# Eight expert tiles between the steps of the last chunk's layer norm and routing

**Profiler page.** One profiled execution on the slowest core, in us unless ns is written; L12 is line 12 of the kernel. 1 busy time (PEld: TensorE's weight loads), 2 busy tenths in 40 slices (PEclk: granted clock), 3 DMA queues, 4 the chain that ended last, 5 costly groups with the idle time before them and its releaser, 6 DMA issues.

```text
span 934.4 us, 17792 instructions
## 1 busy us (share of the span) xinstructions
PE 708.9 (76%) x5348; PEld 457.7 (49%) x5349; DVE 583.8 (62%) x1124; ACT 469.7 (50%) x789; POOL 491.0 (53%) x426
## 2 busy tenths in 40 slices
PE   2244668777858779586786408999999999999993
PEld 1111123232413324132232306888888888888882
DVE  6897879688697976879777542555543333333330
ACT  3233346655455564454643206777765555555550
POOL 3376678755878776787777440223332222233222
PEclk8555578785877867787697657999999999999997
DMA  6999401001111110111001112555553233223311
GB/s 216 302 294 296 114 14 55 24 1 46 46 63 41 38 61 29 63 47 41 17 17 51 55 58 75 137 137 139 150 108 52 48 51 54 46 46 51 51 23 22
DMA packets 63985, 74.30 MB, mean 80 GB/s; under 512 B 5896, under 2 KB 57647, under 8 KB 63665
## 3 DMA queue, kind: packets, MB, share of 16 engines
q1 hardware_dynamic: 51632, 57.90, 21.3%
q0 software_dynamic: 12288, 15.58, 9.7%
HBM read 31.44 MB, written 43.52 MB: 80 GB/s over the span
## 4 chain that ended last, share of the span: by engine, by line
PE 59%; DVE 18%; issue 9%; ACT 8%; DMA 2%; POOL 2%; SPq 0%; POOLq 0%; ACTq 0%; DVEq 0%
PE bank L1687 6%; PE ybank L1564 6%; PE bank L1689 6%; PE bank L1688 6%; DVE weights L1152 5%; PE pre L1575 4%; PE pre L1703 4%; PE pre L1702 4%; PE pre L1704 4%; PE bank L1506 2%; PE ybank L1702 2%; PE ybank L1704 2%; PE ybank L1703 2%; ACT arena L804 2%; PE misc L1671 1%
## 5 line engine op out<-in xcount | busy, mean ns | idle before, releaser
L726 POOL DMA_INDIRECT out<-arena x64 | 103.1, 1611 | 267.8 <-DVE arena L1423 238.5
L687 POOL TENSOR_TENSOR weights<-weights,arena 128x512 f32<-128x512 f32 x128 | 175.5, 1372 | 48.8 <-DVE weights L1158 33.3
L1404 DVE SCALAR_TENSOR_TENSOR arena<-arena 128x512 f16<-128x512 f32 x128 | 88.5, 692 | 98.0 <-ACT arena L912 97.7
L1687 PE MATMUL bank<-arena,weights 128*128 128x256 f16 x512 | 141.1, 276 | 3.4 <-ACT arena L902 3.4
L1688 PE MATMUL bank<-arena,weights 128*128 128x256 f16 x512 | 140.7, 275 | 0.0
L1689 PE MATMUL bank<-arena,weights 128*128 128x256 f16 x512 | 140.2, 274 | 0.0
L908 ACT ACTIVATE arena<-bank 128x512 f32<-128x512 f32 x128 | 76.5, 598 | 122.9 <-PE bank L1689 118.5
L1152 DVE TENSOR_TENSOR_SCAN weights<-arena,bank 128x512 f32<-128x512 f32 x58 | 70.3, 1213 | 67.9 <-issue 39.3
L804 ACT ACTIVATE arena<-bank 128x504 f32<-128x504 f32 x100 | 59.0, 590 | 105.5 <-PE bank L1506 102.6
L1564 PE MATMUL ybank<-weights,sel 128*32 128x512 f32 x512 | 98.5, 856 | 4.0 <-POOL weights L687 4.0
L1506 PE MATMUL bank<-arena 64*128 64x256 f16 x256 | 60.6, 326 | 50.2 <-ACT arena L804 15.6
(11 more groups left out here) (265 smaller groups left out, 1615.4 us busy)
## 6 DMA issues: line engine op xcount, KB each, us to landing
dispatch_rows<-weights SPq DMA_DIRECT2D x18, 1192.5 KB, 16.1
arena<-in_w SPq DMA_DIRECT2D x64, 256.0 KB, 3.9
arena<-dispatch_rows SPq DMA_DIRECT2D x33, 265.0 KB, 2.9
out<-rows SPq DMA_DIRECT2D x8, 512.0 KB, 3.4
weights<-in_a_log SPq DMA_DIRECT2D x1, 2048.0 KB, 10.7
weights<-level_scratch SPq DMA_DIRECT2D x1, 1024.0 KB, 5.7
out<-arena POOLq DMA_INDIRECT x64, 3.8
weights<-in_w_inT SPq DMA_DIRECT2D x2, 256.0 KB, 2.9
```

The source lines that it names most:

```text
L687: g.tensor_tensor(pair, pair, c_sb[c % 2].unsqueeze(1).to_broadcast([P, 2, PAIRS]), ALU.mult).then_inc(odd_p, 1)
L726: g.indirect_dma_start(out=out, out_offset=bass.IndirectOffsetOnAxis(tok_i[s][:, k:k + 1], 0), in_=y_sb[s][:, k, :], in_offset=None, compu ...
L1687: mm(o, wh, x_T[s][:, 0, c, :], start=(c == 0), stop=False)
```

**Old kernel.**

- time, median of 3 runs: 937.14 us (934.03 to 939.94)
- profiled execution, its own time: 936.17 us
- span of the profile: 934.4 us
- TensorE busy: 708.9 us (76%)
- VectorE busy: 583.8 us (62%)
- ScalarE busy: 469.7 us (50%)
- GpSimd busy: 491.0 us (53%)

**Computes.**

```python
h = level_emb[levels(x)] * 0.15                         # 4096 x 256
h = h + attn(layernorm(h))       # scan over 128 positions, 256 channels x 16 states, then a layer norm
x2 = layernorm(h)
logits = x2 @ router_w.T                                # 8 experts
top_v, top_i = top_k(softmax(logits), 2)                # renormalised to gates
# per expert and rank: first C = 1280 tokens by position (cumsum of one-hots), later ones dropped
hid = gelu(expert_in @ w1[e])                           # 256 -> 1024
y = hid @ w2[e]                                         # 1024 -> 256
out = h + sum_k gate_k * y[token, k]
```

**Change tried.** Eight tiles (`E_TILES`), taken from those tiles of the first four experts that chunks 0 to 4 (`E_CHUNK = 4`) have filled, get a list of their own, made in small steps during chunk 7. Their rows are loaded when the last scan inputs have been expanded, and the instructions of tiles 0 to 4 are put between the slots of the two rounds after the last chunk; the barrier `scan_phase_over` is gone. The list of the other tiles begins at tile 8. Early tiles use two PSUM banks for the first product and one for the second. Four experts' weights instead of three are split during the scan, five pieces a chunk instead of four, and the split of later experts begins two tiles later. Buffers are laid out anew so that the tiles' buffers don't overlap what the last chunk still reads.

```diff
-        FIRST_LATE = 3
-        LATE_PER_STEP = 4
+        FIRST_LATE = 4
+        LATE_PER_STEP, LATE_STEP = 4, 2
+        E_TILES, E_CHUNK = 8, 4
...
+        def h_bank(i, b):
+            return bank[1 + b % 2] if isinstance(i, int) and i < E_TILES else bank[b]
+
+        def y_bank(i, s):
+            return ybank if isinstance(i, int) and i < E_TILES else yb[s]
...
-        EARLY_CHUNKS = 6
-        PER_CHUNK = FIRST_LATE * PIECES // EARLY_CHUNKS
+        PER_CHUNK = 5
...
# SyncE
+            def first_loads():
+
+                for k in range(2):
+                    sp_.wait_ge(scattered[k], 16 * 2 * TILES * ((E_CHUNK + 2 - k) // 2))
+                sp_.wait_ge(tiles_early, 1)
+                sp_.wait_ge(a_ready, a_at["A", NG - 1, 0] + 1)
+                sp_.wait_ge(b_ready, b_at["B", NG - 1, 0] + 1)
+                for i in range(FR):
+                    load_x(i, i, True)
...
+            BEGUN = 5
+            between = {(NCHUNK, 0): first_loads, (NCHUNK, 10): lambda: step(0, 0), (NCHUNK, 26): lambda: step(0, 1),
+                       (NCHUNK + 1, 2): lambda: step(0, 2), (NCHUNK + 1, 16): lambda: step(1, 0),
+                       (NCHUNK + 1, 24): lambda: step(1, 1)}
...
-            sp_.wait_ge(scan_phase_over, 3)
...
# GpSimd, behind the scatters of chunk 6 and before those of chunk 7
+                if c == NCHUNK + 1:
+                    for i in range(BEGUN):
+                        step(0, i)
...
# ScalarE
+            BEGUN = 4
+            between = {(NCHUNK, 0): first_take, (NCHUNK, 4): first_rows, (NCHUNK, 7): second_rows,
+                       (NCHUNK + 1, 0): lambda: step(0, 1), (NCHUNK + 1, 9): lambda: step(0, 2),
+                       (NCHUNK + 1, 26): lambda: step(1, 0)}
...
# VectorE
+            EARLY_STEPS = 13
...
+            BEGUN = 4
+            between = {(NCHUNK, 0): lambda: meta(0, 0, 0), (NCHUNK, 8): second_half, (NCHUNK, 18): lambda: next_tiles(0, 0),
+                       (NCHUNK, 24): lambda: this_tile(0, 0), (NCHUNK + 1, 2): lambda: both(0, 1),
+                       (NCHUNK + 1, 16): lambda: both(0, 2)}
...
+                    if c == E_CHUNK + 3:
+                        for k in (2 * (q - 1), 2 * (q - 1) + 1):
+                            if 0 <= k < EARLY_STEPS:
+                                early_list(k)
...
+                    if (c, q) == (NCHUNK + 1, GROUPS - 1):
+                        final_list()
+                        both(1, 0)
...
# TensorE
+            def first_tile():
+
+                pe.wait_ge(scan_done, NG)
+                pe.wait_ge(ca_copied, NG)
+                pe.wait_ge(tiles_early, 1)
+                pe.wait_ge(w_lo, pieces_before(0))
+                turn_rows(0, 0, 0)
+                first_product(0, 0)
+                turn_rows(1, 1, 0)
+
+            BEGUN = 4
+            between = {(NCHUNK, 0): first_tile, (NCHUNK, 6): lambda: next_tiles(0, 0), (NCHUNK, 16): lambda: this_tile(0, 0),
+                       (NCHUNK, 24): lambda: next_tiles(0, 1), (NCHUNK, 28): lambda: this_tile(0, 1),
+                       (NCHUNK + 1, 0): lambda: next_tiles(0, 2), (NCHUNK + 1, 10): lambda: this_tile(0, 2),
+                       (NCHUNK + 1, 16): lambda: next_tiles(1, 0), (NCHUNK + 1, 26): lambda: this_tile(1, 0)}
...
-            pe.drain().then_inc(scan_phase_over, 1)
-            pe.wait_ge(scan_phase_over, 3)
             pe.wait_ge(tiles_ready, 1)
```

More of the change, by code:

```diff
@@ L150, in program, with skip_to, rows_h @@
         stage = part(0, 2 * PIECE)
+        def skip_to(at):
+            assert used[1] <= at
+            used[1] = at
         x_in = [part(1, 2 * XW).rearrange("p (s w) -> p s w", s=2) for _ in range(FR)]
         x_T = [part(1, 2 * 2 * TT, f16).rearrange("p (l c t) -> p l c t", l=2, c=2) for _ in range(FR)]
-        h_hi = [part(1, EXPERTS * TT, f16).rearrange("p (j t) -> p j t", j=8) for _ in range(FR)]
-        h_lo = [part(1, EXPERTS * TT, f16).rearrange("p (j t) -> p j t", j=8) for _ in range(FR)]
-        g_sb = [part(1, 2 * TT) for _ in range(4)]
-        y_sb = [part(1, 2 * HID).rearrange("p (s n) -> p s n", s=2) for _ in range(FR)]
-        late_stage = [part(1, PIECE) for _ in range(4)]
+        tgate = [part(1, 2) for k in range(FR)]
+        gate = [part(1, 2) for k in range(FR)]
+        tok_i = [part(1, 2, i32) for k in range(FR)]
+        def rows_h():
+            return [part(1, EXPERTS * TT, f16).rearrange("p (j t) -> p j t", j=8) for _ in range(2)]
+        h0_pair = rows_h()
+        g_sb = [part(1, 2 * TT)]
+        skip_to(SMALL_START)
+        y_sb = [part(1, 2 * HID).rearrange("p (s n) -> p s n", s=2) for _ in range(FR)]
+        late_stage = [part(1, PIECE) for _ in range(2)]
+        skip_to(PAIRS_START)
+        g_sb += [part(1, 2 * TT) for _ in range(3)]
+        h1_pair = rows_h()
+        late_stage += [part(1, PIECE) for _ in range(2)]
+        h2_pair = rows_h()
+        h_hi, h_lo = [list(t) for t in zip(h0_pair, h1_pair, h2_pair)]
         SEGS = 2 * CHUNK // SEQ
@@ L296, in program @@
         starts = sb("starts", [1, NE])
+        taken = sb("taken", [1, NE])
+        end_pad = sb("end_pad", [1, FIRST_LATE + 1])
+        e_base, e_pad = sb("e_base", [1, E_TILES]), sb("e_pad", [1, E_TILES])
         row_at = [0]
@@ L396, in program, with same_bank_before @@
         b_at = {item: k for k, item in enumerate(B_ORDER)}
+        b_bank = [k % 2 if k <= b_at["B", NG - 1, 0] else 0 for k in range(len(B_ORDER))]
+        def same_bank_before(at):
+            return next((B_ORDER[k] for k in range(at - 1, -1, -1) if b_bank[k] == b_bank[at]), None)
         VEC_EVEN = [4, 9, 14]
@@ L409, in program @@
         T_PROJECT, T_BASE = (9, 10, 11, 12), 20
-        EARLY_CHUNKS = 6
-        PER_CHUNK = FIRST_LATE * PIECES // EARLY_CHUNKS
+        PER_CHUNK = 5
         def piece_slot(k):
-            return 4 + 7 * k
+            return 3 + 6 * k
         def early_pieces(c):
-            return [PER_CHUNK * (c - 1) + k for k in range(PER_CHUNK)] if 1 <= c <= EARLY_CHUNKS else []
+            t = PER_CHUNK * (c - 1)
+            return list(range(t, min(t + PER_CHUNK, FIRST_LATE * PIECES))) if c >= 1 else []
         def late_pieces(i):
-            t = FIRST_LATE * PIECES + LATE_PER_STEP * i
-            return list(range(t, min(t + LATE_PER_STEP, EXPERTS * PIECES)))
+            t = FIRST_LATE * PIECES + LATE_PER_STEP * (i - LATE_STEP)
+            return list(range(t, min(t + LATE_PER_STEP, EXPERTS * PIECES))) if i >= LATE_STEP else []
         def pieces_before(i):
@@ L450, in tile_steps @@
             for i in range(FR * PEELED):
-                for part_, _ in parts:
-                    part_(i // FR, i % FR)
+                for part_, _, begun in parts:
+                    if i >= begun:
+                        part_(i // FR, i % FR)
             with eng.Fori(PEELED, -(-MAX_TILES // FR)) as m:
                 for u in range(FR):
-                    for part_, tiles_ahead in parts:
+                    for part_, tiles_ahead, _ in parts:
                         with eng.If(count > FR * m + u + tiles_ahead):
@@ L523, in store_h, with load_x, step @@
                 dma(rows, rows4[:, :, :]).then_inc(h_stored, 16)
+            def load_x(i, s, first):
+                if not first:
+                    sp_.wait_ge(f_tp, i - FR + 1)
+                    sp_.wait_ge(f_meta, i - FR + 1)
+                row = sp_.value_load(tile_row[0:1, bass.ds(i, 1)], min_val=0, max_val=DUMMY_ROW)
+                dma(x_in[s], rows_dram[bass.ds(row, TT), :].rearrange("(s p) w -> p s w", p=P)).then_inc(f_in[s], 16)
+            def first_loads():
[6 more added lines that the diff above has]
+                    load_x(i, i, True)
+            def step(m, u):
+                load_x(FR * (m + 1) + u, u, False)
+                if isinstance(m, int):
+                    pieces = late_pieces(FR * m + u + 1)
+                    if FR * m + u + 1 == LATE_STEP:
+                        sp_.wait_ge(hb_ready, NCHUNK)
+                    for t in pieces:
+                        load_piece(t)
+            BEGUN = 5
+            between = {(NCHUNK, 0): first_loads, (NCHUNK, 10): lambda: step(0, 0), (NCHUNK, 26): lambda: step(0, 1),
+                       (NCHUNK + 1, 2): lambda: step(0, 2), (NCHUNK + 1, 16): lambda: step(1, 0),
+                       (NCHUNK + 1, 24): lambda: step(1, 1)}
             def body(c, main, prev, prev2):
@@ L538, in _ @@
             sp_.wait_ge(tiles_ready, 1)
-            sp_.wait_ge(scan_phase_over, 3)
[L541 to L561, removed]
+            tile_steps(sp_, (step, 2, BEGUN))
         @block.gpsimd
@@ L696, in send, with step @@
                     oob_is_err=False).then_inc(scattered[cp % 2], 16)
+            def step(m, u):
+                i, s, _ = ahead(m, u, 0)
+                pool.wait_ge(f_ys, i + 1)
+                pool.wait_ge(f_meta, i + 1)
+                if not isinstance(i, int) or i > 0:
+                    pool.wait_ge(f_out, sums_sent)
```

(267 more changed lines are left out.)

187 lines of the change are left out of this document (89 added, 98 removed).

**Effect.** New time over old: 0.9893, so faster.

The changed kernel took 927.28 us (median of 5 runs, 925.9 to 928.92) against 937.14 us before (5 runs, 934.03 to 939.94); the ratio is 0.9893 with a 95% interval of 0.9863 to 0.9923. It is faster by about 1%, 9.9 us. The profiled execution took 927.28 us, its span is 925.5 us.

A forecast was written before the change was run, and what follows sets the result against it. A chain, the last chunk's layer norm and routing, was taken to bound the scan's end. Removing 44.5 us and adding 10 + 11 + 5.5 + 2 = 28.5 took 937.14 to 921 us, 918 with 3 us gained by older work; range 898 to 938.

The forecast's parts named there:

- TensorE's idle time is the ceiling, because a chain of norm and routing steps and not an engine bounds the end of the scan: End of scan, 500 to 600 us: TensorE waits for the last chunk's layer norm and routing; at most 44.5 us removable.
- About 10 us of the idle time stay: Tail: early products delay the routing and wait for ScalarE and VectorE in turn, leaving some 10 us of TensorE idle time.
- Nine products at a mean clock of 0.8 cost 11 us more, and the older work gains 3 us: Tail: nine products of 5.0 us at full clock cost 11 us more at 0.8; existing work gains some 3 us.
- A fourth expert's weights and the early list cost 5.5 + 2 us in the scan: VectorE: eight weight-split pieces like the 692 ns split add 5.5 us; early-list steps in the last chunk add about 2 us.
- The change is slower, about 952 us, if the clock stays at half: Tail: matmuls take 0.21 us, nine products cost 45 us more instead of 11; slower by over 1% had chance 0.14.

**Why the direction was right and the size only half.**

**The measured outcome and its main cause.** The change gained 9.9 us of 937.14, where 19 were forecast (918 us). At the end of the scan TensorE idled 44.5 us in the kernel before, and with the eight tiles put there it still idles 35.0 us. That difference, 9.5 us, accounts for the gain: the span fell by 8.9 us. Seven traces bear it out: the span less TensorE's idle time between 500 and 640 us hardly moves, while the span moves by 22 us.

| kernel | span | idle 500 to 640 us | difference |
|---|---|---|---|
| before | 934.4 | 44.5 | 889.9 |
| the change | 925.5 | 35.0 | 890.5 |
| all tile pieces behind the routing | 917.2 | 26.0 | 891.2 |
| chunk 4's scatters earlier | 917.7 | 25.9 | 891.8 |
| list wait off the early tiles | 920.6 | 30.9 | 889.7 |
| both of these | 912.3 | 22.0 | 890.3 |
| router transposes ahead of a tile | 920.5 | 31.0 | 889.5 |

The work around the idle time stays the same within 2.3 us, so what these kernels gained is, to that accuracy, the idle time that went. Three causes hold the 35.0 us, two of them shown by taking them away: the first tile's rows wait 12.8 us for a scatter of chunk 4 (sent earlier, the wait is 2.9 us and the kernel takes 919.07 us), TensorE waits 6.6 us for a tile list that its next tile does not need (taken off, the span falls 4.9 us and the median of the times 3.2), and both together give 914.08 us. The third, 14.8 us of waits on ScalarE (7.2 + 4.9 + 2.7), was tried in one place: with the last chunk's router transposes and their copies ahead of one tile, one wait of 4.2 us became 0.7, the idle time fell by 4.0 us and the span by 5.0. The rest of it is not shown by an edit; of the 4.9 us the trace says that ScalarE stood until 555.98 us at a square root whose input VectorE had not finished, with the third tile's gelus behind it.

**Step by step.**

- *TensorE's idle time is the ceiling, because a chain of norm and routing steps and not an engine bounds the end of the scan.* Right: where waits were taken away the span fell, by 13.2 us with two of them gone, and the table shows the rest unchanged.
- *About 10 us of the idle time stay.* This is the term that was mis-sized: 35.0 us. The prediction counted the products that would stand ahead of the last routing, nine, and up to TensorE's wait for the list the trace has five first and four second products; but it did not follow the conditions under which the first one may start and the sixth tile may go on. It took those waits as some 10 us in all; one scatter alone cost 12.8.
- *Nine products at a mean clock of 0.8 cost 11 us more, and the older work gains 3 us.* The cost was put too high. Up to 640 us, 67 of the tiles' matmuls went at half clock, 0.21 us apart instead of 0.11, and in the kernel before 34 did; that is some 3.5 us more, an estimate from these rows. The older steps gained: the last chunk's router logits took 1.85 us instead of 3.55. The granted clock was 0.98 between 530 and 560 us, where before, with 6.02 us of work in 30, it was 0.50; from 500 to 640 us its mean rose from 0.80 to 0.89. The Trainium skill, page "TensorE: Matmul & The Clock Gate", Part 1, says the clock gate follows how busy the array has been; these rows agree. Span less idle time moved by 0.6 us, so costs and gains nearly cancel.
- *A fourth expert's weights and the early list cost 5.5 + 2 us in the scan.* VectorE's busy time in the first 500 us did rise by 11.1 us (403.7 to 414.8), but the last group's scan began at 502.53 us instead of 501.86. Busy time on an engine with gaps was counted as time on the path; it cost 0.7 us.
- *The change is slower, about 952 us, if the clock stays at half.* It did not stay there, as the 0.98 between 530 and 560 us shows.

Summed up, the forecast was 44.5 - 10 - 15.5 = 19 us, where the 15.5 are 11 + 5.5 + 2 less the 3 us that older work gains. The traces have 44.5 - 35.0 - 0.6 = 8.9 us of span. One term was 25 us too small and the others together 15 us too large. That the two errors pull against each other is luck: with the idle term alone put right the same sum gives about 943 us, slower than before and outside the range of 898 to 938 us, which was wide enough to hold no change at all.

**What the interleaving is worth.** The last chunk's first scatter moved from 544.95 to 597.43 us. That looks like the fault, but a later routing costs nothing while TensorE is full. With all tile pieces behind the routing the kernel takes 919.04 us and the scatter goes out at 546.33; with the pieces left between the steps and the two waits removed it takes 914.08 us. Placing tiles in the hole is the better plan, and in the change the waits at its two ends made it the worse one. What is left of ScalarE's waits was not taken further.

**What to carry to other kernels.**

When work is moved into an idle stretch of the engine that bounds the rest, forecast the idle time that remains, not the work that moves in: list what the first piece must wait for (here a scatter that another engine sent behind all its other work) and what the last piece must wait for before the engine is full. Then walk each helper engine's program order across the seam, since a copy that the bounding engine needs next can stand behind work that nobody waits for. Added busy time on an engine that has gaps is not a cost until a chain shows it.

**What the runs showed of the hardware that was not expected.**

The tail of the changed kernel switches ScalarE between the tables for the square roots of the layer norm and for the gates and gelus of the tiles more often: five table loads between 500 and 640 us instead of two, 1283 ns each. The kernel before ran one small gelu behind its last copy for the router; its load at 534.70 us fell into a stretch in which ScalarE had nothing else to do until 561.46 us, and the tiles' gates (a tanh) and gelus then needed no load. The change leaves this gelu out, and two loads stand on the chain that ended last: at 514.41 us ahead of the first tile's gate and copy, and at 556.21 us ahead of the third tile's gelus, inside a wait of 4.9 us. That is about 2.5 us of the 14.8 us that TensorE waits for ScalarE, an estimate from the two durations that no run tried. ScalarE's timeline in the changed kernel:

```profile
555.98 0.21 ACT L905 ACTIVATE nrm<-nrm 128x4 f32<-128x4 f32 x1 [11.60 <-DVE nrm L1258]
556.21 1.28 ACT L934 ACT_TABLE_LOAD   x1
557.50 0.60 ACT L934 ACTIVATE arena<-bank 128x512 f32<-128x512 f32 x1
```

The Trainium skill, page "ScalarE: Activation LUTs", section "What ACT_TABLE_LOAD costs", gives about 1283 ns for the load and about 1380 ns for a drain with it. The load agrees to the nanosecond; of the drain nothing is seen here, since the gelu starts 1.29 us after the load began and the load 0.02 us after the square root ended.
